# Norm centring and spread by fp32r halves in the mixed turns, first norm's steps one position later, router bias on VectorE

## What was changed

In the mixed turns (first norm of groups 0 to 6, second norm of groups 0 to 4) the tokens are split into a high and a low fp32r half before the centring, and the inverse spread into two fp32r diagonals before the spread; each of the two matmuls becomes a pair of fp32r matmuls. ScalarE takes the high half of the tokens; VectorE (first norm) or GpSimd (second norm) the low one. Centring, square, variance, addition, inversion of the first norm move one position later; its spread goes behind `project_out`, the second norm's behind `weigh` and `scores`. The router's bias, a matmul with one row, becomes an addition on VectorE over a bias that is loaded on all partitions.

```diff
...
-                     (rb_sb[:, :], router_b.rearrange("(a e) -> a e", a=1)),
+                     (rb_sb[:, :], router_b.rearrange("(a e) -> a e", a=1).to_broadcast([P, E])),
...
+            def invert_halves(n, a, l, other, m):
+
+                pool.wait_ge(l["ve"], n + 1)
+                pool.tensor_tensor(inv[0:PN, a + 1, :], inv[0:PN, a, :], minus_half[0:PN, :], ALU.pow).then_inc(l["inv"], 1)
+                pool.wait_ge(l["inv"], 3 * n + 1)
+                pool.tensor_copy(inv_hi[0:PN, :], inv[0:PN, a + 1, :]).then_inc(l["inv"], 1)
+                pool.wait_ge(l["inv"], 3 * n + 2)
+                pool.tensor_tensor(inv_lo[0:PN, :], inv[0:PN, a + 1, :], inv_hi[0:PN, :].bitcast(F32), ALU.subtract).then_inc(l["inv"], 1)
+                pool.wait_ge(l["inv"], 3 * n + 3)
+                if n:
+                    pool.wait_ge(l["wide"], n)
+                if m:
+                    pool.wait_ge(other["wide"], m)
+                for half, part in ((diag_hi, inv_hi), (diag_lo, inv_lo)):
+                    pool.tensor_tensor(half[0:PN, :].rearrange("p (a n) -> p a n", a=GP),
+                                       ident[0:PN, 0:PN].rearrange("p (a n) -> p a n", a=1).to_broadcast([PN, GP, PN]),
+                                       part[0:PN, :].bitcast(F32).rearrange("p (a n) -> p a n", n=1).to_broadcast([PN, GP, PN]),
+                                       ALU.mult).then_inc(l["diag"], 1)
...
+            pool.tensor_copy(ones_r[:, :], ones_sq[:, :]).then_inc(s_centring, 1)
...
+            def low_tokens(g):
+
+                pool.wait_ge(l2["hi"], g + 1)
+                pool.tensor_tensor(h_lo[:, :], hT[:, g * GN:(g + 1) * GN], h_hi[:, :].bitcast(F32), ALU.subtract).then_inc(l2["lo"], 1)
...
                     for g in due(t, pos, "invert"):
-                        invert(g, 2, l2, norm_buffers(g)[1])
-                    if pos == 1 and first_norm(t) is not None:
-                        invert(first_norm(t), 0, ln, diag)
+                        invert_halves(g, 2, l2, ln, min(g + 3, GROUPS - 1))
+                    if pos == 2 and first_norm(t) is not None:
+                        invert_halves(first_norm(t), 0, ln, l2, max(first_norm(t) - 2, 0))
                     for g in due(t, pos, "x_lo"):
                         if g < LAST_MIXED:
                             low_part(g)
+                    for g in due(t, pos, "h_lo"):
+                        if g <= LAST_MIXED:
+                            low_tokens(g)
...
+            def centre_halves(n, l):
+
+                pe.wait_ge(l["lo"], n + 1)
+                pe.matmul(ps[:, LN_BANK, 0:GN], centring_r[:, :], h_lo[:, :], start=True, stop=False)
+                pe.matmul(ps[:, LN_BANK, 0:GN], centring_r[:, :], h_hi[:, :], start=False, stop=True).then_inc(l["xc"], 1)
...
+            def spread_halves(n, l, bank):
+
+                pe.wait_ge(l["diag"], 2 * n + 2)
+                pe.matmul(ps[:, bank, 0:GN], ones_r[0:PN, :], diag_lo[0:PN, :], start=True, stop=False)
+                pe.matmul(ps[:, bank, 0:GN], ones_r[0:PN, :], diag_hi[0:PN, :], start=False, stop=True).then_inc(l["wide"], 1)
...
-            pe.wait_ge(s_centring, 1)
+            pe.wait_ge(s_centring, 3)
...
-                pe.matmul(out, ones_row[:, :], rb_sb[:, :].rearrange("p (a e) -> p a e", a=1)
-                          .to_broadcast([1, RT, E]), start=True, stop=False, skip_group_check=True)
                 for k, at_col in enumerate(rt_cols):
                     mm = pe.matmul(out[:, k * E:(k + 1) * E], norm_buffers(g)[2][:, at_col:at_col + P], rw_sb[:, :],
-                                   start=False, stop=(k == RT - 1), skip_group_check=True)
+                                   start=True, stop=True)
...
-                    if pos == 0 and first_norm(t) is not None:
-                        first_centre(first_norm(t))
                     for g in due(t, pos, "variance"):
                         second_variance(g)
                     if pos == 1 and quad(t, 4) is not None:
                         flip(t - 4)
                     if pos == 1 and first_norm(t) is not None:
+                        first_centre(first_norm(t))
+                    if pos == 2 and first_norm(t) is not None:
                         variance(first_norm(t), ln, LN_BANK, sq)
-                    for g in due(t, pos, "spread"):
-                        second_spread(g)
                     if pos == 2 and quad(t, 4) is not None:
                         weigh(t - 4)
                     if pos == 2 and quad(t, 3) is not None:
                         scores(t - 3)
-                    if pos == 3 and first_norm(t) is not None:
-                        spread(first_norm(t), ln, LN_BANK, diag)
+                    for g in due(t, pos, "spread"):
+                        spread_halves(g, l2, LN_BANK)
                     if pos == 3 and quad(t, 4) is not None:
                         project_out(t - 4)
+                    if pos == 3 and first_norm(t) is not None:
+                        spread_halves(first_norm(t), ln, LN_BANK)
...
+            def high_first(g):
+
+                act.wait_ge(s_tok_out, g + 1)
+                if g:
+                    act.wait_ge(ln["xc"], g)
+                if g >= 3:
+                    act.wait_ge(l2["xc"], g - 2)
+                act.activation(h_hi[:, :], hT[:, g * GN:(g + 1) * GN], ACT.Copy).then_inc(ln["hi"], 1)
+
+            def high_second(g):
+
+                act.wait_ge(at_s["res"], 2 * (g + 1))
+                act.wait_ge(ln["xc"], g + 3)
+                act.activation(h_hi[:, :], hT[:, g * GN:(g + 1) * GN], ACT.Copy).then_inc(l2["hi"], 1)
...
                         tokens_out(first_norm(t))
+                        high_first(first_norm(t))
                     for g in due(t, pos, "square"):
                         second_square(g)
                     if pos == 0 and quad(t, 3) is not None:
                         heads(t - 3)
-                    if pos == 0 and first_norm(t) is not None:
-                        first_square(first_norm(t))
                     if pos == 1 and quad(t, 4) is not None:
                         flipped(t - 4)
+                    if pos == 1 and first_norm(t) is not None:
+                        first_square(first_norm(t))
                     if pos == 2 and quad(t, 4) is not None:
                         mixed(t - 4)
+                    for g in due(t, pos, "h_hi"):
+                        if g <= LAST_MIXED:
+                            high_second(g)
...
-                    chain(g, 1, dve.reduce_max(rmax, scores, AX_X))
-                    dve.tensor_tensor(rp, scores, wide(rmax), ALU.subtract).then_inc(r_s["sub"], 1)
+                    chain(g, 1, dve.tensor_tensor(rp, scores, rb_sb[:, :].rearrange("p (t e) -> p t e", t=1)
+                                                  .to_broadcast([P, RT, E]), ALU.add))
+                    chain(g, 2, dve.reduce_max(rmax, rp, AX_X))
+                    dve.tensor_tensor(rp, rp, wide(rmax), ALU.subtract).then_inc(r_s["sub"], 1)
...
+            def low_first(g):
+
+                dve.wait_ge(ln["hi"], g + 1)
+                dve.tensor_tensor(h_lo[:, :], hT[:, g * GN:(g + 1) * GN], h_hi[:, :].bitcast(F32), ALU.subtract).then_inc(ln["lo"], 1)
...
                     for g in due(t, pos, "eps"):
                         second_eps(g)
-                    if pos == 1 and first_norm(t) is not None:
+                    if pos == 0 and first_norm(t) is not None:
+                        low_first(first_norm(t))
+                    if pos == 2 and first_norm(t) is not None:
                         plus_eps(first_norm(t), 0, ln)
                     for g in due(t, pos, "scaled"):
                         second_normal(g)
                     if pos == 2 and quad(t, 3) is not None:
                         shift(t - 3)
+                    if pos == 3 and quad(t, 4) is not None:
+                        residual(t - 4)
                     if pos == 3 and first_norm(t) is not None:
                         first_normal(first_norm(t))
-                    if pos == 3 and quad(t, 4) is not None:
-                        residual(t - 4)
                     if pos < 4 and embedded(t)[0] + 1 < GROUPS:
                         frames_lo(embedded(t)[0] + 1, embedded(t)[1] + pos)
...
```

More of the change, by code:

```diff
@@ L48, in audio_tower @@
     LASTDROP = DROP - 8 * (ROUNDS - 1)
-    ROUTE_STEPS = 2 * ROUNDS + 7
+    ROUTE_STEPS = 2 * ROUNDS + 8
     comb_dram = nc.dram_tensor("comb_scratch", (E, TOK), F32).ap()
@@ L64, in audio_tower @@
         ones_mean = sb("ones_mean", [P, P])
-        ones_row = sb("ones_row", [1, P])
         centring = sb("centring", [P, P])
@@ L74, in audio_tower @@
         rw_sb = sb("rw_sb", [P, E])
-        rb_sb = sb("rb_sb", [1, E])
+        rb_sb = sb("rb_sb", [P, E])
         b1_raw = sb("b1_raw", [P, P])
@@ L88, in audio_tower @@
         inv = sb("inv", [P, 4, GP])
+        inv_hi = sb("inv_hi", [P, GP], F32R)
```

(70 more changed lines are left out.)

## The program it belongs to

```python
def _layernorm(x, axis=-1, eps=1e-05):
    m = jnp.mean(x, axis=axis, keepdims=True)
    v = jnp.var(x, axis=axis, keepdims=True)
    return (x - m) / jnp.sqrt(v + eps)

# tokens: x (64, 375, 128) in patches of 16 frames, stride 8, by W, plus b -> h (64, 46, 128)
h = tok(x)
h = h + attn(_layernorm(h), w_qkv, w_out, b_out)         # 8 heads of 16
h = h + ffn(_layernorm(h), w1, b1, w2, b2, router_w, router_b)

def ffn(x, ...):                                         # 64 experts, hidden 256, top 42
    probs = softmax(x @ router_w + router_b)
    top_w, top_idx = top_k(probs, 42); top_w = softmax(top_w)
    comb = zeros(N, 64).at[arange(N)[:, None], top_idx].set(top_w)
    y = einsum('teh,ehd->ted', gelu(einsum('td,edh->teh', x, w1) + b1), w2) + b2
    return einsum('ted,te->td', y, comb)
```

## Where the time went without the edit

| | |
|---|---|
| median of 3 runs | 1276.5 us (1276.42 to 1276.56) |
| profiled execution: time, span | 1275.26 us, 1273.5 us |
| busy: TensorE, VectorE, ScalarE, GpSimd | 1246.9, 1104.4, 953.2, 328.7 us |
| 120 to 150 us (mixed turns): TensorE, VectorE, ScalarE, GpSimd busy | 30.00, 22.35, 18.80, 14.54 us |
| 200 to 220 us (tail): the same | 16.42, 16.13, 12.59, 13.22 us |
| TensorE's waits for others, 30 to 200 us | 1.9 us, three kinds |
| centring L508, busy (instructions) | 13.4 us (32) |
| spread L522, busy | 13.8 us (32) |
| router bias L653, busy | 5.1 us (16) |

### Profiler output for the unedited kernel

The page is one execution under the profiler, slowest core; times in us unless marked ns, Lnnn a source line. Parts: engine busy times, 40 slices in busy tenths (PEclk is TensorE's granted clock), DMA queues, the critical chain, the costliest instruction groups (busy, mean ns, idle before and its releaser), DMA issues.

```text
span 1273.5 us, 21753 instructions
## 1 busy us (share of the span) xinstructions
PE 1246.9 (98%) x6828; PEld 1034.9 (81%) x6828; DVE 1104.4 (87%) x1350; ACT 953.2 (75%) x1453; POOL 328.7 (26%) x290
## 2 busy tenths in 40 slices
PE   6999998999999999999999999999999999999998
PEld 6888885588888888888888888888888888888886
DVE  3457768699999999999999999999999999999997
ACT  3456556578888888888888888888888888888886
POOL 2334436022222222222222222222222222222220
PEclk8999999799999999999999999999999999999999
DMA  7322100333333333333333333333333333333321
GB/s 195 86 70 66 38 1 24 106 112 112 111 111 111 111 111 111 111 111 111 111 111 111 111 111 111 111 111 111 111 111 111 111 111 111 111 111 111 111 103 48
DMA packets 44850, 129.69 MB, mean 102 GB/s; under 512 B 4818, under 2 KB 32786, under 8 KB 36754
## 3 DMA queue, kind: packets, MB, share of 16 engines
q1 hardware_dynamic: 44566, 128.49, 30.8%
q10 hardware_dynamic: 252, 0.77, 0.3%
HBM read 126.98 MB, written 2.26 MB: 101 GB/s over the span
## 4 chain that ended last, share of the span: by engine, by line
PE 92%; DVE 3%; issue 1%; DMA 1%; ACT 1%; POOL 1%; SPq 0%; DVEq 0%; ACTq 0%; POOLq 0%
PE ps L766 14%; PE ps L756 13%; PE ps L757 13%; PE ps L755 13%; PE ps L768 13%; PE ps L767 13%; PE ps L484 2%; PE ps L500 2%; PE ps L501 1%; PE ps L502 1%; PE ps L591 1%; PE ps L508 1%; PE ps L522 1%; PE ps L579 1%; DMA gbuf<-in_x 1%
## 5 line engine op out<-in xcount | busy, mean ns | idle before, releaser
L1000 ACT ACTIVATE gbuf<-ps,b_col 128x512 f32<-128x512 f32 (+1 forms) x768 | 511.7, 667 | 201.0 <-PE ps L757 200.8
L1243 DVE TENSOR_TENSOR gbuf<-gbuf,cbuf 128x1024 f32<-128x1024 f32 (+1 forms) x384 | 511.5, 1332 | 71.3 <-ACT gbuf L1000 58.1
L1250 DVE TENSOR_TENSOR parts_lo<-gbuf,parts_hi 128x1024 fp32r<-128x1024 f32 (+1 forms) x384 | 475.0, 1237 | 6.9 <-ACT parts_hi L1009 6.9
L1009 ACT ACTIVATE parts_hi<-gbuf 128x1024 fp32r<-128x1024 f32 (+1 forms) x384 | 390.3, 1017 | 5.7 <-DVE gbuf L1243 5.7
L766 PE MATMUL ps<-parts_lo,w_hi 128*128 128x512 f32 (+1 forms) x768 | 300.0, 391 | 1.4 <-DVE parts_lo L1250 1.1
L755 PE MATMUL ps<-x_lo,w_hi 128*128 128x512 f32 (+1 forms) x768 | 294.3, 383 | 2.0 <-ACT gbuf L1000 1.9
L756 PE MATMUL ps<-x_hi,w_lo 128*128 128x512 f32 (+1 forms) x768 | 295.7, 385 | 0.0
L757 PE MATMUL ps<-x_hi,w_hi 128*128 128x512 f32 (+1 forms) x768 | 295.0, 384 | 0.0
L768 PE MATMUL ps<-parts_hi,w_hi 128*128 128x512 f32 (+1 forms) x768 | 293.6, 382 | 0.0
L767 PE MATMUL ps<-parts_hi,w_lo 128*128 128x512 f32 (+1 forms) x768 | 293.1, 382 | 0.0
L373 POOL TENSOR_TENSOR pool_tick<-eps_cols 128x1 f32<-128x1 f32 x62 | 12.0, 193 | 767.1 <-PE ps L768 767.1
(11 more groups left out here) (131 smaller groups left out, 834.9 us busy)
## 6 DMA issues: line engine op xcount, KB each, us to landing
cbuf<-comb_scratch SPq DMA_DIRECT2D x62, 1472.0 KB, 6.3
w_raw<-in_L_ffn_w SPq DMA_DIRECT2D x128, 128.0 KB, 5.9
gbuf<-in_x SPq DMA_DIRECT2D x30, 256.0 KB
gbuf<-in_x SPq DMA_DIRECT2D x30, 112.0 KB
cbuf<-comb_scratch SPq DMA_DIRECT2D x4, 512.0 KB, 4.7
out_y<-cbuf SPq DMA_DIRECT2D x5, 256.0 KB, 2.8
W_raw<-in_L_tok_W SPq DMA_DIRECT2D x1, 1024.0 KB, 5.4
cbuf<-comb_scratch SPq DMA_DIRECT2D x2, 448.0 KB, 4.4
```

What stands on the lines that cost most here:

```text
L1000: act.activation(gbuf[:, gs, s:s + m], ps[:, 6 + t % 2, 0:m], ACT.Gelu, bias=b1_col[:, b, :]).then_inc(gelu_done, 1)
L1009: act.activation(g_hi[:, gs, s:s + n], gbuf[:, gs, s:s + n], ACT.Copy).then_inc(hi_done, 1)
L1243: dve.tensor_tensor(gbuf[:, gs, s:s + n], gbuf[:, gs, s:s + n], cbuf[:, cs, s:s + n], ALU.mult).then_inc(mul_done, 1)
L1250: dve.tensor_tensor(g_lo[:, gs, s:s + n], gbuf[:, gs, s:s + n], g_hi[:, gs, s:s + n].bitcast(F32), ALU.subtract).then_inc(lo_done, 1)
```

## Timing with the edit

The kernel now needs 0.69% more time.

| | before | after |
|---|---|---|
| median of 4 runs | 1276.46 us (1276.24 to 1276.56) | 1285.74 us (1285.53 to 1286.15) |
| ratio | | 1.0069, 95% interval 1.0058 to 1.0081 |
| profiled execution: time, span | 1275.26, 1273.5 us | 1285.93, 1284.2 us |

The changed kernel is slower by 9.3 us, where 1275.0 us was forecast. These are lines of its page: the engines' busy times, and their shares of the chain that ended last.

The account below looks back on a forecast made before the run. TensorE was taken to bound the mixed turns: 11.7 us of its work shed, 10.4 us back as waits, 1.3 us net, predicting 1275.0 us, between 1270.0 and 1280.0 us.

Parts of the forecast that it names:

- 11.7 us of TensorE work shed: Mixed turns: 24 centrings and spreads in fp32r shed 9.1 us, five bias matmuls 2.6 us, together 11.7 us.
- 10.4 us of new waits: Mixed turns, TensorE: 5 us for the spread, 3.6 us for the low half, 1.8 us for flips.
- TensorE as the bound: Mixed turns, 30 to 180 us: TensorE always busy, waits under 2 us in all, so work shed is gained.
- removed bias matmul: Router's bias on TensorE: some 0.5 us each, five in the mixed turns, 2.6 us; in the tail VectorE's addition matches it.
- Price of a pair of fp32r matmuls: Centrings and spreads: a pair costs 0.34 us against 0.72 us in fp32; 24 times 0.38 is 9.1 us.
- 0.3 us for a flip: Flips, reached earlier, wait some 0.3 us for GpSimd, six times: 1.8 us.
- 0.9 us for the tokens' low half: Four turns: TensorE wants the low half near 121.6, gets it near 122.5; 3.6 us in all.
- 0.5 us for the spread: Variance to spread grows to about 3.5 us against TensorE's 3.0 us of work: 0.5 us waiting in six turns.
- A wait of 2 us for the second diagonal: First turn with a first norm, no attention work to put in between: TensorE waits 2 us before the spread.
- The other side: Waits add up as VectorE and ScalarE run later with frames' halves: 0.5 us in eight turns, 1279.5 us; slower, chance 0.25.
- the place behind the router's first search: VectorE, four turns: the low half stands behind that search, ending where the frames' subtraction starts at 121.89; costs 3.6 us.

## Afterwards

### Why the prediction was wrong

The forecast was 1275.0 us, 11.7 us of TensorE work shed and 10.4 us of new waits; measured were 1285.7 us, 9.3 us over the kernel before.

**Main cause.** The first norm, moved one position later and fed by halves, makes TensorE wait in every even turn, the turns that hold a first norm. With the first norm alone put back to fp32 at its old places, and all else of the change kept, the kernel took 1272.4 us, 3.2 us less than the kernel before. With the first norm in fp32 but at its later places it took 1.7 us more than before, so place costs 4.9 us and halves, on top of it, 7.6 us. 1.5 us of the latter are a stretch at 1.2 GHz behind the longest of the waits.

**TensorE as the bound, and the second norm and bias: right in the odd turns.** It was said that TensorE bounds the mixed turns. By the forecast's prices, two pairs for two fp32 matmuls and a removed bias matmul save 1.3 us in an odd turn, which has a second norm and no first. Turns 7, 9, 11 and 13 became 1.1 to 1.2 us shorter. In two even turns something was taken back, which the forecast left out: with the first norm wholly put back, turns 8 and 10 were still 0.63 us longer than before, and in turn 10 TensorE waited 0.48 us for tokens that ScalarE took up 0.77 us later in the turn, behind two router passes that wait for VectorE, which now also adds the bias (0.35 us).

**Price of a pair of fp32r matmuls: too low, and of an fp32 spread too high.** The prediction took 0.34 us for a pair, twice the 0.17 us between embedding matmuls in a row. Behind fp32 work or a wait the first of a pair holds TensorE 0.24 to 0.28 us, so a centring took 0.41 us and a spread 0.45 us. It also took the fp32 centring's 0.72 us for the spread, which had held TensorE 0.62 us. In the two steps of one turn 0.48 us were saved, not 0.76 us.

**The step that failed: the waits of the even turns.** For a later even turn the prediction laid out 0.3 us for a flip (TensorE's transposes of the softmax weights, which GpSimd prepares), 0.9 us for the tokens' low half, in four turns, and 0.5 us for the spread. In turn 10 they were 0.62, 0.99 and 0.56 us, reckoned from the starts, and a fourth was left out: the first embedding of a group needs the bank of PSUM that ScalarE empties, and with the centring gone from in front of it TensorE stood there 0.39 us. Together 2.56 us, less the 0.48 us saved, is 2.08 us, and the turn grew by 2.09 us. In turns 4 and 6, where next to nothing was forecast (0.5 + 0.3 - 0.76 us), 1.3 us were lost; the forecast of 0.3 us for a flip missed there by most, with 1.10 us in turn 4. The centring had been what TensorE did while ScalarE and GpSimd finished; its removal from position 0 uncovered both.

**The sum.** By the lengths of the turns the seven even ones, 2 to 14, grew by 11.8 us although they shed 7 times 0.48 us, so the waits cost about 15.1 us where 10.4 us were forecast. The work shed was about 3.4 us there and, net, 5.1 us in the odd turns, 8.5 us where 11.7 us were forecast. The slow clock (1.5 us) was forecast at nothing.

**Turn 2: the wait right, what it triggers missed.** A wait of 2 us for the second diagonal was forecast, 2.04 us came. But behind it the granted clock fell to 1.2 GHz and turn 3 took 1.53 us more. Putting the first norm of group 0 back alone won 3.1 us: 1.6 us of turn 2 and 1.5 us of turn 3.

**The other side.** The sentence on the way to a slower kernel had the right direction, waits that add up from turn to turn, but gave it 1279.5 us; its 0.5 us in eight turns, on top of the forecast, is 1279.0 us. Likewise 1276.5 us less 1.3 us is 1275.2 us and not 1275.0 us. It named only later frames' halves, and left out the bank, the flips' true size and the clock.

**Not the low half's place in VectorE's queue.** The prediction blamed the place behind the router's first search for 3.6 us. The wait existed (3.1 us in the records), but with the subtraction moved ahead of that search the kernel took 1286.1 us, no less than the 1285.7 us. The subtraction then ran beside a GpSimd product and took 1.63 us instead of 0.61 us, the variance's addition came later behind the searches, and TensorE's waits for the second diagonal grew from 4.7 to 8.1 us. Of the two kinds of halves, tried one at a time at the later places, the diagonals cost 4.7 us and the tokens 1.3 us; together they cost 7.6 us. That the diagonals weigh more is shown, as every run with the diagonals alone took longer than every run with the tokens alone. That the two worsen each other is not shown: each of these kernels' intervals reaches 1 to 2 us to either side.

**Open.** Halves at the old positions were not tried, and the bias's addition was not tried alone. In the profiled executions 0.64 us lie ahead of turn 1; these starts differed by up to 1.3 us between the kernels of this study, and no run isolates them.

### What to carry to other kernels

A cheaper matmul is worth its price only where its operands are ready as early as before: count the preparation on the other engines into the chain that the matmul waits for, and compare it with the work that TensorE has in between. When a step is moved away from a place, look at what it covered there, as its neighbours' waits come to light; the same change without the first norm's part was a gain of 3.2 us. Where TensorE, busy until then, waited 2.0 to 2.1 us, the stretch at 1.2 GHz behind the wait cost another 1.5 to 2.6 us.

### What the runs showed of the hardware

- A VectorE subtraction with both inputs in SBUF (128x368) took 0.48 us where it started ahead of a GpSimd product, 0.61 us where it started 0.21 us before the end of one, and 1.63 us where a GpSimd product had started 0.19 us before it. In the last two cases it ended 0.40 and 0.39 us after that product.
- A `tensor_scalar` on 128x3 elements took 1.08 us in turn 10 of the changed kernel, ending at 127.53 with GpSimd's product of 126.08 (1.43 us, to 127.51). The frames' subtractions, with one input in PSUM, stayed at 0.53 to 0.55 us throughout.
- After a wait of 2.04 us TensorE's granted clock was 0.54 in the stretch from 41 to 44 us. Between 60 and 180 us of the same kernel, with waits under 1 us in the records, it stayed at 1.00, and so it did with waits of up to 1.47 us in the kernel that took the tokens' low half ahead of the router's search.
- Two fp32r matmuls of 368 columns held TensorE 0.41 to 0.45 us behind other work or a wait, where two in a row hold it 0.34 us.
